# The last tile's chain of a fused convolution and recurrence kernel, reworked by image

## The edit

All of it concerns the last tile (and the place of two waits). Its W1 sums go to banks 2, 3 and 1 in place of 6, 7 and 1. The residual, the transposes and the split into high and low part go by image (two chunks), in banks 0 and 5. Two of the four chunks of the normalisation move from ScalarE to VectorE. The low part is formed ahead of the output sum y of tile 6 in VectorE's stream, and the W1 products take the low part last of three. The W2 sums of the two images go to banks 6 and 7, and y and its store go by image. The four matmuls of ones near the end (keep_warm with counts 1 and 3, each recorded as two) are removed.

```diff
-WARM_TAIL = (1, 3)
+M1_LAST = (2, 3, 1)
...
+        def m1_bank(t, j):
+            return bank[(M1_LAST if is_last(t) else M1_BANK)[j]]
+        def last_bank(h):
+            return bank[(T_BANK, 5)[h]]
...
+            for h in range(2):
+                sp.wait_ge(s["y_ready"], TILES + h)
+                sp.dma_start(out_d[TILES - 1][:, h, :], y[:, chunks(h)]).then_inc(s["y_stored"], 16)
...
-                    scale_rows(xn4, x4, rs4, s["xn4_ready"])
+                    scale_rows(xn4, x4, rs4, s["xn4_ready"], range(2) if is_last(m) else range(CHUNKS))
...
+                if is_last(m):
+                    wait(act, s["x4_lo"], m)
+                    wait(act, s["hid1_psum"], 3 * m)
+                    for h in range(2):
+                        act.wait_ge(s["tr4_done"], m + 1 + h)
+                        act.activation(xh4[0:D, half(h)], last_bank(h)[0:D, half(0)], ACT.Copy)\
+                           .then_inc(s["x4_split"], 1)
...
+            def ln4_last(m):
+                dve.wait_ge(s["ln4_step"], m + 1)
+                dve.wait_ge(s["tr4_done"], m)
+                for k in (2, 3):
+                    dve.tensor_scalar(xn4[:, k * D:(k + 1) * D], x4[:, k * D:(k + 1) * D], rs4[:, k:k + 1], None,
+                                      ALU.mult).then_inc(s["xn4_ready"], 1)
+                wait(dve, s["hid1_psum"], 3 * m)
+                for h in range(2):
+                    dve.wait_ge(s["x4_split"], m + 1 + h)
+                    dve.tensor_tensor(xl4[0:D, half(h)], last_bank(h)[0:D, half(0)], xh4[0:D, half(h)].bitcast(F32),
+                                      ALU.subtract).then_inc(s["x4_lo"], 1)
...
+                if is_last(m):
...
+                    for h in range(2):
+                        dve.wait_ge(s["trh_done"], m + 1 + h)
+                        dve.tensor_tensor(x4[:, chunks(h)], last_bank(h)[:, 0:2 * D], x_tile(m)[:, chunks(h)], ALU.add)\
+                           .then_inc(s["x4_ready"], 1)
+                        dve.wait_ge(s["x4_ready"], m + 1 + h)
+                        dve.bn_stats(st4[:, 6 * h:6 * h + 6], pairs(x4)[h]).then_inc(s["bn4_step"], 1)
...
+                    ln4_last(m)
...
+                if is_last(g):
+                    dve.wait_ge(s["x4b_ready"], g + 1)
+                    wait(dve, s["y_stored"], 16 * g)
+                    for h in range(2):
+                        dve.wait_ge(s["m2_done"], g + 1 + h)
+                        dve.tensor_tensor(y[:, chunks(h)], bank[(V_BANK, 7)[h]][:, 0:2 * D], x4b[:, chunks(h)], ALU.add)\
+                           .then_inc(s["y_ready"], 1)
...
+            def last_three(dst, wh, wl, xh, xl):
+                pe.matmul(dst, wh, xh, start=True, stop=False)
+                pe.matmul(dst, wl, xh, start=False, stop=False)
+                pe.wait_ge(s["x4_lo"], TILES + 1)
+                return pe.matmul(dst, wh, xl, start=False, stop=True)
...
-                        if j == 0:
+                        if j == 0 and is_last(g):
+                            pe.wait_ge(s["x4_split"], TILES + 1)
+                        elif j == 0:
                             pe.wait_ge(s["x4_lo"], g + 1)
...
                             wait(pe, s["y_ready"], g)
...
+                    if is_last(g):
+                        pe.wait_ge(s["gelu1_done"], 3 * g + j + 1)
+                        if j == 0:
+                            pe.wait_ge(s["y_ready"], g)
+                        for k in range(CHUNKS):
+                            last = pe.matmul(bank[(V_BANK, 7)[k // 2]][:, (k % 2) * D:(k % 2 + 1) * D],
+                                             hid1[:, j * TILE + k * P:j * TILE + (k + 1) * P],
+                                             wc1("m2", j * D, (j + 1) * D), start=(j == 0 and k % 2 == 0),
+                                             stop=(j == HJ - 1), skip_group_check=True)
+                            if j == HJ - 1 and k % 2 == 1:
+                                last.then_inc(s["m2_done"], 1)
...
-                if is_last(g):
-                    keep_warm(WARM_TAIL[1])
                 m1(0)
...
                 if is_last(m):
-                    keep_warm(WARM_TAIL[0])
                     ln4_transposes(m)
```

More of the change, by code:

```diff
@@ L248, in w_out_bank, with x4_count, chunks @@
             return bank[1 if t >= TILES - 1 else 0]
+        def m1_bank(t, j):
+            return bank[(M1_LAST if is_last(t) else M1_BANK)[j]]
+        def last_bank(h):
+            return bank[(T_BANK, 5)[h]]
+        def x4_count(t):
+            return t + 2 if is_last(t) else t + 1
+        def chunks(h):
+            return slice(2 * h * D, 2 * (h + 1) * D)
         def gu_bank(t):
@@ L306, in _ @@
                 load_x(t)
-            for t in range(TILES):
+            for t in range(TILES - 1):
                 sp.wait_ge(s["y_ready"], t + 1)
                 sp.dma_start(out_d[t], y[:, :].rearrange("p (i f) -> p i f", i=2)).then_inc(s["y_stored"], 16)
-            sp.wait_ge(s["y_stored"], 16 * TILES)
+            for h in range(2):
+                sp.wait_ge(s["y_ready"], TILES + h)
+                sp.dma_start(out_d[TILES - 1][:, h, :], y[:, chunks(h)]).then_inc(s["y_stored"], 16)
+            sp.wait_ge(s["y_stored"], 16 * (TILES + 1))
         @block.gpsimd
@@ L478, in body1 @@
                     wait(pool, s["y_ready"], m)
+                    pool.wait_ge(s["x4_ready"], x4_count(m))
                     add_row(x4b[:, :], x4[:, :], rows[:, 2 * D:3 * D], s["x4b_ready"])
@@ L692, in evac_gu, with scale_rows @@
                                    bias=B["u_neg_half"][0:D], scale=-0.5).then_inc(s["gu_ready"], 1)
-            def scale_rows(xn, v, rs, ready):
-                for k in range(CHUNKS):
+            def scale_rows(xn, v, rs, ready, which=range(CHUNKS)):
+                for k in which:
                     act.activation(xn[:, k * D:(k + 1) * D], v[:, k * D:(k + 1) * D], ACT.Copy,
@@ L708, in normalize4 @@
                     act.wait_ge(s["ln4_step"], m + 1)
-                    act.wait_ge(s["x4_ready"], m + 1)
+                    act.wait_ge(s["x4_ready"], x4_count(m))
                     wait(act, s["tr4_done"], m)
-                    scale_rows(xn4, x4, rs4, s["xn4_ready"])
+                    scale_rows(xn4, x4, rs4, s["xn4_ready"], range(2) if is_last(m) else range(CHUNKS))
             def turn():
@@ L730, in gelu @@
                         act.wait_ge(s["hid1_psum"], 3 * g + j + 1)
-                        act.activation(hid1[:, j * TILE:(j + 1) * TILE], bank[M1_BANK[j]][:, :],
+                        act.activation(hid1[:, j * TILE:(j + 1) * TILE], m1_bank(g, j)[:, :],
                                        ACT.Gelu_apprx_tanh, bias=B[f"m1_{j}"]).then_inc(s["gelu1_done"], 1)
@@ L740, in body1 @@
                 split3(f)
-                if tile_known(m):
+                if is_last(m):
[5 more added lines that the diff above has]
+                           .then_inc(s["x4_split"], 1)
+                elif tile_known(m):
                     act.wait_ge(s["tr4_done"], m + 1)
@@ L807, in ln3_low @@
                        .then_inc(s["x3_lo"], 1)
+            def ln4_last(m):
[9 more added lines that the diff above has]
+                                      ALU.subtract).then_inc(s["x4_lo"], 1)
             def ln4_low(m):
-                if tile_known(m):
+                if tile_known(m) and not is_last(m):
                     dve.wait_ge(s["x4_split"], m + 1)
@@ L943, in body1 @@
                     first_h(c)
-                if tile_known(m):
+                if is_last(m):
+                    wait(dve, s["xn4_ready"], 4 * m)
+                    wait(dve, s["x4b_ready"], m)
+                    wait(dve, s["ln4_step"], m)
+                    for h in range(2):
[4 more added lines that the diff above has]
+                        dve.bn_stats(st4[:, 6 * h:6 * h + 6], pairs(x4)[h]).then_inc(s["bn4_step"], 1)
+                    dve.wait_ge(s["bn4_step"], 2 * m + 2)
+                    dve.tensor_scalar(var4[:, :], st4[:, 2:12:3], 1.0 / D, EPS1, ALU.mult, ALU.add)\
+                       .then_inc(s["var4_ready"], 1)
+                    ln4_last(m)
+                elif tile_known(m):
                     dve.wait_ge(s["trh_done"], m + 1)
@@ L964, in body1 @@
                     residual3(TILES - 1, bank[V_BANK])
-                if tile_known(g):
+                if is_last(g):
[5 more added lines that the diff above has]
+                           .then_inc(s["y_ready"], 1)
+                elif tile_known(g):
                     dve.wait_ge(s["x4b_ready"], g + 1)
@@ L1308, in ln4_transposes @@
                 pe.wait_ge(s["xn4_ready"], 4 * m + 4)
-                pe.wait_ge(s["x4_ready"], m + 1)
+                pe.wait_ge(s["x4_ready"], x4_count(m))
                 if tile_known(m + 2):
                     pe.wait_ge(s["x3_lo"], m + 3)
-                transposes(bank[T_BANK], xn4, s["tr4_done"])
+                if is_last(m):
```

(25 more changed lines are left out.)

## The program it belongs to

```python
def _L1_conv_ref(x, ...):
    xn = _ln(x, norm1_scale, norm1_bias)
    u = jnp.einsum('bhwc,cd->bhwd', xn, Wu) + bu
    g = jax.nn.sigmoid(jnp.einsum('bhwc,cd->bhwd', xn, Wg) + bg)

    def step(h, _):
        h = g * jnp.einsum('bhwc,cd->bhwd', h, A) + (1.0 - g) * u
        return (h, None)
    h_last, _ = jax.lax.scan(step, jnp.zeros_like(u), None, length=T)   # T = 8
    x = x + h_last
    xn2 = _ln(x, norm2_scale, norm2_bias)
    m = jax.nn.gelu(jnp.einsum('bhwc,cf->bhwf', xn2, mlp_w1) + mlp_b1)  # f = 384
    m = jnp.einsum('bhwf,fc->bhwc', m, mlp_w2) + mlp_b2
    return x + m
```

## The kernel as it stood

| | us |
|---|---|
| median of 3 runs (lowest, highest) | 244.82 (244.03, 245.47) |
| the profiled execution's own time | 244.01 |
| its span in the trace | 242.2 |
| TensorE matmul (PE) busy | 231.8 (96%) |
| VectorE (DVE) busy | 186.7 (77%) |
| ScalarE (ACT) busy | 132.9 (55%) |
| GpSimd (POOL) busy | 128.4 (53%) |

### Its profile

How to read it: one execution, slowest core, us unless ns; L and a number is a source line. 1 busy time by engine, 2 the same in 40 slices (tenths; PEclk the granted TensorE clock), 3 DMA queues, 4 the chain that set the end, 5 groups by cost and what they waited for, 6 DMA issues and landing times.

```text
span 242.2 us, 4138 instructions
## 1 busy us (share of the span) xinstructions
PE 231.8 (96%) x1384; PEld 187.2 (77%) x1384; DVE 186.7 (77%) x460; ACT 132.9 (55%) x300; POOL 128.4 (53%) x163
## 2 busy tenths in 40 slices
PE   8599898999999999999999999999999999999994
PEld 6488676969697979787787878778787878878674
DVE  5499999999999999995468596886858687685610
ACT  4547876768585866465824828172643727252341
POOL 6571977687859492927685443516153453314310
PEclk9979999999999999999999999999999999999998
DMA  6830000000000000000000000000101010010111
GB/s 127 280 113 3 1 1 1 3 0 0 3 0 1 3 1 0 3 0 0 0 3 1 0 3 0 3 31 4 32 1 32 3 32 0 3 32 0 37 32 32
DMA packets 5621, 4.99 MB, mean 21 GB/s; under 512 B 512, under 2 KB 5344, under 8 KB 5600
## 3 DMA queue, kind: packets, MB, share of 16 engines
q1 hardware_dynamic: 5168, 4.49, 5.9%
q10 hardware_dynamic: 432, 0.23, 0.7%
HBM read 3.15 MB, written 1.57 MB: 20 GB/s over the span
## 4 chain that ended last, share of the span: by engine, by line
PE 84%; DVE 9%; issue 3%; ACT 2%; POOL 1%; DVEq 0%; ACTq 0%; POOLq 0%
PE bank L1130 10%; PE pM L1086 8%; PE bank L1229 7%; PE pA L1130 7%; PE pM L1338 6%; PE bank L1064 6%; PE pM L1069 5%; PE pM L1070 4%; PE pM L1071 4%; PE bank L1264 3%; PE bank L1007 2%; PE bank L1019 2%; PE bank L1166 2%; PE bank L1269 2%; PE pA L1154 2%
## 5 line engine op out<-in xcount | busy, mean ns | idle before, releaser
L334 POOL TENSOR_TENSOR rs<-var,power 128x4 f32<-128x4 f32 x32 | 32.5, 1015 | 49.7 <-DVE var L764 49.6
L839 DVE SCALAR_TENSOR_TENSOR cA<-pA,cols,cA 128x528 f32<-128x528 f32 x56 | 42.4, 756 | 1.7 <-ACT cA L597 1.3
L911 DVE SCALAR_TENSOR_TENSOR q<-th,bank 96x256 f32<-96x256 f32 x48 | 19.9, 417 | 11.2 <-PE bank L1130 10.3
L839 DVE SCALAR_TENSOR_TENSOR cB<-bank,cols,cB 128x256 f32<-128x256 f32 x56 | 26.5, 473 | 0.0
L1338 PEld LDWEIGHTS pM<-w,hid 128*128 128x128 f32 x192 | 24.3, 192 | 1.2
L1130 PE MATMUL pA<-q,a_half 96*96 96x256 f32 x96 | 24.8, 380 | 0.1
L1338 PE MATMUL pM<-w,hid 128*128 128x96 f32 x192 | 24.3, 272 | 0.0
L1086 PE MATMUL pM<-w,hid 128*128 128x96 f32 x192 | 23.9, 272 | 0.0
L1086 PEld LDWEIGHTS pM<-w,hid 128*128 128x128 f32 x192 | 23.4, 192 | 0.5
L1229 PE MATMUL bank<-local,mix 128*128 128x384 f32 x64 | 22.1, 488 | 0.0
L331 POOL TENSOR_TENSOR xl<-xc,xh 96x512 fp32r<-96x512 f32 x15 | 19.0, 1269 | 5.3 <-ACT xh L494 5.2
(11 more groups left out here) (208 smaller groups left out, 576.7 us busy)
## 6 DMA issues: line engine op xcount, KB each, us to landing
x_all<-in_x SPq DMA_DIRECT2D x8, 192.0 KB, 2.7
out<-y SPq DMA_DIRECT2D x8, 192.0 KB, 2.0
w<-in_w SPq DMA_DIRECT2D x1, 480.0 KB, 7.4
w<-in_w SPq DMA_DIRECT2D x1, 336.0 KB, 6.6
mix<-in_mix SPq DMA_DIRECT2D x1, 256.0 KB, 6.8
w<-in_w SPq DMA_DIRECT2D x1, 144.0 KB, 3.1
rows<-in_rows ACTq DMA_DIRECT2D x1, 144.0 KB, 6.0
w<-in_w SPq DMA_DIRECT2D x1, 96.0 KB, 6.2
```

The source lines that it names most:

```text
L334: pool.tensor_tensor(rs[:, :], var[:, :], power[:, :], ALU.pow).then_inc(step, 1)
L839: dve.scalar_tensor_tensor(out=acc, in0=src, scalar=col(f"k{'AB'[grp]}{k}"), in1=acc, op0=ALU.mult, op1=ALU.add).then_inc(s["conv_step"], 1)
L911: dve.scalar_tensor_tensor(out=moved(c, k + 1)[0:D, half(h)], in0=th[c % 2][0:D, half(h)], scalar=1.0, in1=step_bank(k, h), op0=ALU.add, o ...
```

## Timing with the edit

The kernel now needs 1.2% less time.

| | before | after |
|---|---|---|
| median of 4 runs, us | 244.53 | 241.77 |
| lowest to highest, us | 244.03 to 245.47 | 241.10 to 242.62 |
| the profiled execution's own time, us | 244.01 | 241.1 |
| its span, us | 242.2 | 239.3 |

The ratio is 0.9884, with a 95% interval from 0.9839 to 0.993: about 1.2% faster. (With its fourth run the median of before is 244.53, not 244.82.) Ratios go by the fast runs alone, so they need not be quotients of the medians; two of the ten runs of the kernel before without its products of ones (246.71 and 248.82 us) were slow, and no trace shows why.

What follows compares the result with a forecast made beforehand. TensorE was taken to bound the kernel up to its last steps, so only the last 12 us could move; W1 1.75, output sum 0.15 and store 0.1 made 1.8 to 2.0 us gained: 242.9 us, between 242.0 and 243.9.

Steps and rivals of the forecast that it cites:

- The products of ones: Ahead of the last tile's W1: they fill a gap of 1.32 us on TensorE and cost nothing themselves.
- The rival: At W1 and W2: without products of ones TensorE's clock halves, 5 us take up to 10, end near 248; slower: 0.04.
- W1 earlier by 1.75 us: Last tile's W1 starts without a gap at about 232.3 in place of 234.08, 1.75 us gained; its length stays.
- The output sum in halves, 0.15 us: Last tile's y: half is added under the last W2 products, saving some 0.15 of 0.56 us.
- The last store, 0.1 us: End of the kernel: the smaller last store saves perhaps 0.1 us.
- The residual and statistics by image: Last tile: gain nothing; the first half starts 0.3 us earlier, but two more fixed costs eat it.
- The normalisation: Last tile, on two engines: ends about 0.58 us earlier, at 230.6 (half of 1.17).
- The transposes: Last tile, behind the normalisation that ends about 0.58 us earlier: they end near 231.3 in place of 231.86.

## Afterwards

### Why the prediction was right in kind and too small in size

The direction and the mechanism held: the kernel is faster by about 1.2% (244.53 to 241.77 us), and most of the time, 1.93 of 2.61 us, was won ahead of the last tile's W1. The sizes did not: three terms of the sum were too small, W1 and its start most of all. But 241.77 lies below the forecast range of 242.0 to 243.9, and the point, 242.9, is 1.13 us too high. The forecast gain was 1.9 us from a median of 244.82; the stretch from the last tile's last recurrence sum on VectorE to the end of the trace measured 16.05 us before and 13.44 after, a gain of 2.61. So some 0.7 us of the miss are terms of the sum that were put too small, 0.29 us is the median of before, which is 244.53 with one more run, and the remaining 0.1 us or so is within the spread of the runs. The terms alone would have given 244.82 - 2.61 = 242.21 us, inside the range; the lower median of before took the time out of it.

**The main cause.** The last tile's W1 products no longer wait for a low part that VectorE formed only behind the output sum y of tile 6. With the old order alone put back into the new kernel the stretch is 14.51 us: 1.07 of the 2.61 us are lost, the largest share of any part, and TensorE waits 0.91 us for the low part. It is not the whole gain. With order and own banks alone in the old kernel, without its products of ones, the stretch is 15.26 us, 0.79 less than 16.05, since whole-tile high and low parts still leave TensorE idle for 0.54 us ahead of W1. The order needs the own banks for W1, since y of tile 6 reads one of the old ones; what the banks are worth by themselves was not measured (an estimate from the trace of the new kernel: the old ones would hold W1 back by 0.7 us or more). With the split by image undone in the new kernel, and the low part no longer last of the W1 passes, it is 14.19, so these two together are worth 0.75. With W2 sums, output sum and store whole again it is 13.96, so the halves are worth 0.52. The two-engine normalisation was not undone; its length in the traces went from 1.17 to 0.64 us, directly on the chain. The shares are worth more or less by what else is in place, and need not add up: those of parts undone in the new kernel make 1.07 + 0.75 + 0.52, with 0.53 for the normalisation 2.87; counted up from the old kernel with 0.79 for the order they make 2.59, near the 2.61 measured.

**The products of ones.** The forecast had it that they fill a wait and cost nothing themselves. This is shown: with them taken out of the old kernel alone, the ratio is 1.0014 (0.9983 to 1.0045) and the stretch 16.03 us. Put back into the new one they cost 1.31 us, because there is no wait left for them to fill. The rival, that TensorE would lose its clock without them, did not come about in the traces: the granted clock was 1.00 even where the old kernel without them left TensorE idle for 1.34 us ahead of W1.

**W1 earlier by 1.75 us: too small.** This is the step that failed by most. The forecast had the last tile's W1 start 1.75 us earlier, at 232.3, and keep its length. By the chain W1 began 7.93 us into the stretch before and 6.00 after, 1.93 earlier, and took 2.36 us before and 2.21 after, 0.15 less; so W2 began 2.08 us earlier (10.29 to 8.21). Two sizes were wrong. Tile 6's last W2 holds the chain for 0.87 us before W1 begins; the forecast let it run for about 1.0, near its recorded length of 1.03, which overlaps what follows: 0.13 us. And the first W1 pass, which now begins under the last products of that W2, takes 0.26 us of the chain, where it took 0.50 when it had to wait for the low part: 0.24 us, of which the wait of 0.10 for the low part in the third pass goes off again. What is left, about 0.06 us, is rounding in the sum.

**The output sum in halves, 0.15 us: half of what it was.** The chain leaves W2 after 20 of 24 records (2.22 us in place of 2.67), and the two halves of y take 0.71 in place of 0.56: 0.45 - 0.15 = 0.30 us. The forecast did not count how much of W2 lies behind the first image's last product: four records, 0.45 us, more than one half of y (0.36).

**The last store, 0.1 us: 0.23.** From the end of y to the end of the span it is 242.2 - 239.79 = 2.41 us before and 239.3 - 237.12 = 2.18 after. A store of 96 KB landed 1.7 us after its issue, one of 192 KB 2.0: half the bytes took 0.3 us off, and most of the time stayed. The Trainium skill, "SBUF — State Buffer", section "The DMA setup-cost knee", has every DMA pay a roughly fixed 2 us that does not scale with its bytes. The trace agrees that most of the time is fixed, but 1.7 us in all is already less than that figure.

**The residual and statistics by image** were put at nothing, and gave 0.05 us: the inverse root on GpSimd began 2.80 us into the stretch before and 2.75 after. The forecast had the first half start 0.3 us earlier; it started 0.17 earlier (1.22 to 1.05). The normalisation was put at 0.58 us and gave 0.53 (1.17 to 0.64). The transposes did begin 0.58 earlier in the stretch (5.07 to 4.49), as forecast, because these two small misses cancel; that is luck.

### What to carry to other kernels

At the tail of a pipeline, look at each engine's program order for work of the chain that stands behind work that waits for something later; here one such swap was worth 1.07 us at the end of a kernel whose last stretch takes 13.44, and the filler work that stood in the wait must go with it, because it becomes a cost of 1.31 us. When a gap on TensorE closes, price the gain by the chain of waits and not by recorded lengths: a pass of products that begins under the ones before it added 0.26 us here, and the same pass 0.50 where it had to wait for its operand. For a last output, count how much work lies behind the first half's last input: up to the length of half the sum, that work hides it, less what two halves cost more than the whole (0.15 us here).

### What the runs showed of the hardware that was not expected

The stretch at the end repeated well: 16.05 and 16.03 us in the two kernels that share its chain. The time before it varied by 3 us from one execution to another: the last recurrence sum began at 224.97 us in the kernel before without its products of ones and at 227.94 in the new kernel with the output whole again, although the edits leave the work up to that point alone. The difference arises in the first 22 us: one and the same group of products began at 18.70 us in the first of these traces and at 21.63 in the second. Of these 2.93 us, 1.58 were there when the first products with W_in began (9.00 and 10.58), with a granted clock of 1.00 in the rows of both up to 10 us; where they come from was not followed up. After that the second ran at a lower clock of TensorE. Windows of the kernel before without its products of ones (start and end, length, busy us of PE, PEld, DVE, ACT, POOL, granted clock, DMA share, GB/s):

```profile
12.00:14.00 2.00, 2.00 (x11) 1.74 (x10) 1.93 (x4) 1.41 (x4) 1.63 (x4) 1.00 0.64 178
14.00:16.00 2.00, 2.00 (x13) 1.82 (x12) 1.93 (x6) 0.39 (x1) 1.80 (x2) 1.00 0.41 116
```

Windows of the kernel with the output whole:

```profile
12.00:14.00 2.00, 2.00 (x11) 1.88 (x10) 0.99 (x2) 1.19 (x3) 2.00 (x4) 0.50 0.42 109
14.00:16.00 2.00, 2.00 (x7) 1.62 (x6) 1.93 (x3) 2.00 (x6) 0.70 (x3) 0.50 0.62 188
```

In the second one TensorE ran at half of its clock (1.2 in place of 2.4 GHz), after it had been idle for 2.35 us ahead of its first products with W_in; in the first one it had been idle for 1.71 us and kept the full clock. One group of 18 convolution records took 4.16 us in the first and 5.58 in the second. The length of the idle time alone does not settle it. The old kernel with only order and banks changed was idle for longer at the same place and kept the full clock; its timeline and its window:

```profile
10.17 0.47 PE L1161 MATMUL pA<-xh,wi_h 97*128 97x256 f32 x2 [2.68 <-issue]
```

```profile
12.00:14.00 2.00, 1.89 (x11) 1.48 (x10) 1.93 (x3) 2.00 (x7) 2.00 (x5) 1.00 0.44 106
```

The times of one kernel go with the clock too: of 26 runs of the kernel before, the five with a mean granted clock of 0.998 or 0.999 took 243.0 to 243.52 us, and the eight at 0.983 or 0.986 took 244.56 to 245.43. The Trainium skill, "TensorE: Matmul & The Clock Gate", section "What's actually happening", says that the number of products at the lower clock at a kernel's start varies from run to run. The spread of the mean clock over these 26 runs agrees with it. For a change at the end of a kernel this means that a stretch of the trace tells more than the whole time: these runs of one kernel spread from 243.0 to 245.43 us, almost as much as the effect.
